# TensorE's program on eight cores: one channel sum 21 products later, two sums and the row transposes 6 to 9 products later

## The chip, the cores and the metric

The kernel runs on all 8 cores of one Trainium2 chip. Each core has five engines that run their own programs: TensorE (PE, matrix products), VectorE (DVE), ScalarE (ACT), GpSimd (POOL) and SyncE (SP, which here only issues loads and stores). The metric is the device time of the slowest core, in microseconds (us). All cores run the same program on different slices of the data; they don't wait for each other.

## What is computed

```python
def reference(x, W_base, b_base, W_router, b_router, lora_A, lora_B):   # x: 2 x 2048 x 2048
    xn = layernorm(x)                            # over the last axis
    q  = transpose(xn, (2, 0, 1))                # per position: 2 rows of 2048 channels
    scores = einsum('lnc,lmc->lnm', q, q) / sqrt(2048)     # 2 x 2 for each position
    s  = xn + transpose(einsum('lnm,lmc->lnc', softmax(scores), q), (1, 2, 0))
    logits = xn @ W_router.T + b_router          # 8 experts
    h  = einsum('bsd,edr->bser', xn, lora_A)     # rank 16
    f  = xn @ W_base.T + b_base \
         + einsum('bser,bse,ero->bso', h, sparsemax(logits), lora_B)
    return x + s * silu(f)
```

The scores of a position need sums over all 2048 channels of both rows: of the products of row 0 with the difference of the rows, and of the squared difference.

## The kernel before, in words

A core owns 512 channels of both rows (8 tiles of 128 tokens) and half of the positions. It normalises and transposes its own 8 tiles, and multiplies them by 8 blocks of weights (ob 0 to 7) for two halves of its tokens (tb 0 and 1): 16 groups, f = 0 to 15. Group f is `base(f, first, end)`, which makes three fp16 products (L1337 to L1339) for each of 16 steps k, and `lora(f)`, three more products (L1347 to L1349), whose last one tells ScalarE that the group is finished. ScalarE's `gate(f)` (L679) then reads the group's bank. There are three banks, so `base(f)` from f = 3 on waits for `gate(f - 3)`.

For the scores each core also reads the other 24 tiles of channels, 32 in all. For a pair of tiles VectorE's `stats` and GpSimd's `pair_factors` make the factors of the layer norm, VectorE's `products` (L991 to L1000) and ScalarE's `diff_squared` (L668) the terms, and GpSimd's `fold(r)` (L497) adds two pairs of tiles in two steps. TensorE's channel sum `reduce(r)` (L1301) adds the folded tiles over their 128 channels: two products for the first step of the fold and two for the second, into 4 x 32 rows of the bank `red`; each waits for its step of the fold, and the last one counts up `s_red`. r runs from 0 to 7, so "the fourth channel sum" is `reduce(3)`.

After `reduce(7)` ScalarE's `dots_copy` copies the sums out, TensorE's row transposes `dots()` (L1310) turn them, and VectorE's `weights_of_entries` (L967 to L983) makes the weights of the 2 x 2 softmax. VectorE comes to it after `weights_lo(6, 1)` (L903), and then does the last stage for 16 groups in a row: `difference` (L1006), `half_s` (L1014), `times_gate` (L1022) and `add_x` (L1030, in part on GpSimd, L513).

SyncE issues every load and store from one list, in order, and waits ahead of each where the destination is still in use. The left half of each tile goes into a ring of 10 slots, and `load_own(t)` (L268) waits for whoever used slot t - 10 last:

```python
if before // 2 % 2 == 0:
    sp.wait_ge(s_fold, 2 * (before // 4) + before % 2 + 1)
else:
    sp.wait_ge(s_red, before // 4 + 1)
```

By this `load_own(24)` and `load_own(25)` wait for `reduce(3)`, `load_own(28)` and `load_own(29)` for `reduce(4)`, and `load_own(22)`, `(23)`, `(26)`, `(27)`, `(30)` and `(31)` for steps of a fold. The list around them reads `load_own(22)`, `(23)`, `(24)`, `load_w(5, 0)`, `load_w(5, 1)`, `load_own(25)`, `load_rest(24)` to `(27)`, `load_own(26)`, `load_rest(28)`, `load_own(27)`, `(28)`, `(29)`, `load_rest(29)`, `load_own(30)`, `(31)`, `load_w(6, 0)`, `load_rest(30)`, `(31)`. `load_rest` (L276) brings the right half of a tile, `load_w` (L282) half a block of weights; each is 512 KB.

TensorE's own order is written out by hand, as are those of the other engines:

Of the kernel before, what the change touches and what calls it, by code (L numbers as in the profile page):

```python
# [15 lines left out]
def build(nc, x_nat, w_t, a_t, r_t, lora_b, bias_t, b_router, x_t, out_t):  # L16
# [8 lines left out]

    TILES, P, L = x_nat.shape
    OB, _, KB, _ = w_t.shape
    PAIRS = TILES // 2
    C = PAIRS * P
# [29 lines left out]
    with ExitStack() as ctx:  # L59
# [132 lines left out]
        def own_cols(t):  # L192
            return xo[:, t % XRING, :]
# [10 lines left out]
        def tp_index(t, k):  # L204
            return NQ * t + k + len([m for m in MIX_AFTER if m <= t])

        def mix_index(tb):
            return NQ * MIX_AFTER[tb] + tb


        def pieces(b):
            return 4 if b < 2 else 2

        def pieces_before(b):
            return sum(pieces(k) for k in range(b))
# [19 lines left out]
        def z_bank(f, half=None):  # L235

            return z[f % ZBANKS] if f < GROUPS - 1 or half != 1 else tp[(tp_index(OWN, 0) + 1) % TPBANKS]

        def half_cols(half):
            return slice(0, CH) if half is None else slice(half * CH // 2, (half + 1) * CH // 2)  # L240
# [991 lines left out]
        def _(pe):  # L1232
# [46 lines left out]
            def total(b):  # L1279
                nonlocal totals  # L1280
                pe.wait_ge(s_ssq, 3 + 3 * (b + 1))
                bank_read()
                totals += 1
                mm(sums[:, 2 + 3 * b:5 + 3 * b], ones[:, :], ssq[:, 3 + 3 * b:6 + 3 * b], start=True, stop=True)\
                    .then_inc(s_sum, 1)
# [9 lines left out]
            def reduce(r):  # L1295

                for n in range(2):
                    pe.wait_ge(s_fold, 2 * r + n + 1)
                    for h in range(HL // CH):
                        row = Q * (HL // CH * n + h)  # L1300
                        last = mm(red[row:row + Q, :], ones[:, 0:Q], own_cols(4 * r + 2 + n)[:, h * CH:(h + 1) * CH],  # L1301
                                  start=(r == 0), stop=(r == PAIRS // 2 - 1))
                last.then_inc(s_red, 1)

            def dots():
                i = tp_index(OWN, 0)
                pe.wait_ge(s_lo, i)
                pe.wait_ge(s_rows, 1)
                for b in range(CH // P):
                    last = nc.tensor.transpose(tp[i % TPBANKS][:, b * P:(b + 1) * P], dots_rows[:, b * P:(b + 1) * P],  # L1310
                                               ident[:, :])
                last.then_inc(s_dots, 1)
# [8 lines left out]
            def base(f, first=0, end=KB, half=None):  # L1321

                ob, tb = groups[f]
                w = ob % WRING
                tiles = range(TPB * tb, TPB * (tb + 1)) if half is None else range(TPB * tb + 2 * half, TPB * tb + 2 * half + 2)
                cols = slice(tiles[0] * P, (tiles[-1] + 1) * P)
                out = z_bank(f, half)[:, cols.start - tb * CH:cols.stop - tb * CH]
                if first == 0 and f >= ZBANKS:
                    pe.wait_ge(s_g, f - ZBANKS + 1)
                for k in range(first, end):  # L1330
                    if k % 4 == 0:
                        pe.wait_ge(s_lo, tp_index(tiles[-1], k // 4) + 1)
                    if k % (KB // pieces(ob)) == 0:
                        pe.wait_ge(s_wlo, pieces_before(ob) + pieces(ob) * k // KB + 1)
                    ks = slice(k * P, (k + 1) * P)

                    mm(out, w_hi[:, w, ks], yt_hi[:, k, cols], start=(k == 0 and (half != 1 or f == GROUPS - 1)), stop=False)  # L1337
                    mm(out, w_hi[:, w, ks], yt_lo[:, k, cols], start=False, stop=False)  # L1338
                    mm(out, w_lo[:, w, ks], yt_hi[:, k, cols], start=False, stop=False)  # L1339

            def lora(f, half=None):

                ob, tb = groups[f]
                cols = half_cols(half)
                w, out = ob % WRING, z_bank(f, half)[:, cols]
                pe.wait_ge(s_lo, mix_index(tb) + 1)
                mm(out, b_hi[:, w, :], hwt_hi[:, tb, cols], start=False, stop=False)  # L1347
                mm(out, b_hi[:, w, :], hwt_lo[:, tb, cols], start=False, stop=False)
                mm(out, b_lo[:, w, :], hwt_hi[:, tb, cols], start=False, stop=True).then_inc(s_z, 1)  # L1349
# [85 lines left out]
            lora(4)  # L1435
            base(5, 0, 12)
            total(4)
            reduce(3)
            base(5, 12, 16)
            lora(5)  # L1440
            base(6, 0, 16)
            lora(6)
            base(7, 0, 12)
            total(5)
# [8 lines left out]
            total(6)  # L1453
            base(10, 6, 8)
            reduce(5)
            base(10, 8, 12)
            reduce(6)
            reduce(7)
            base(10, 12, 14)
            dots()  # L1460
            base(10, 14, 16)
            lora(10)
            base(11, 0, 16)
            lora(11)
            total(7)
# [58 lines left out]
```

## Time and profile before

| what | value |
|---|---|
| time, median of 3 runs | 264.72 us (263.98 to 266.06) |
| time of the profiled execution | 264.48 us |
| its span, core 5, the slowest | 262.7 us |
| spans of the cores | 256.7 to 262.7 us |
| busy: PE, DVE, ACT, POOL | 236.3, 227.4, 163.0, 138.7 us |
| read from memory, written | 47.78 MB, 4.19 MB |

The rest of this text takes times from the start of the span of one core, core 5 where none is named. A product's record on TensorE is longer than the distance to the next one, because products overlap: the distance is what counts.

### The profile page before, as it was taken

What the parts mean: (1) busy time and instruction counts of PE and PEld (TensorE: products, weight loads), DVE (VectorE), ACT (ScalarE), POOL (GpSimd) and SP (SyncE); (2) the same over time, 40 slices, a digit from 0 to 9 for tenths busy, and PEclk for the clock granted to TensorE, in tenths of its full rate; (3) what the DMA queues carried; (4) which work ended last, traced back from release to release, by engine and by line L of the source; (5) the groups of instructions that cost most, each with busy time, mean ns of one, the idle gap of its engine ahead of it and who ended that gap; (6) DMA issues with size and microseconds to landing.
All of it is one profiled execution on the core that took longest, in us unless ns stands there. A gap on an engine that the chain in (4) does not pass through costs nothing.

```text
span 262.7 us, 4349 instructions; the slowest of 8 cores (256.7 to 262.7 us)
## 1 busy us (share of the span) xinstructions
PE 236.3 (90%) x1488; PEld 138.6 (53%) x1488; DVE 227.4 (87%) x388; ACT 163.0 (62%) x276; POOL 138.7 (53%) x227
## 2 busy tenths in 40 slices
PE   0387999999999999899979999999969999999990
PEld 0266888889866636344424444444414444444780
DVE  0789999899899969899997796996659999999996
ACT  1079978887967878979779897985363504110100
POOL 2240044278300844549286938789479619299440
PEclk9999999999999999999999999999999999999996
DMA  5999949999899999999979989994004042681563
GB/s 102 289 272 329 272 100 219 223 258 228 318 211 152 259 299 262 200 231 216 256 231 178 357 208 246 220 301 151 0 0 122 0 156 84 210 273 40 138 225 120
DMA packets 17302, 52.26 MB, mean 199 GB/s; under 512 B 2176, under 2 KB 2688, under 8 KB 17280
## 3 DMA queue, kind: packets, MB, share of 16 engines
q1 hardware_dynamic: 17280, 51.99, 73.5%
q8 instruction: 12, 0.20, 0.3%
q14 instruction: 10, 0.08, 0.2%
HBM read 47.78 MB, written 4.19 MB: 198 GB/s over the span
## 4 chain that ended last, share of the span: by engine, by line
DVE 31%; PE 24%; DMA 24%; issue 7%; POOL 4%; DVEq 4%; ACT 3%; SPq 2%; ACTq 0%
DMA xr<-x_nat 24%; DVE xo L1014 9%; PE z L1337 4%; PE z L1338 4%; PE z L1339 4%; DVE w_lo L903 4%; PE hb L1265 4%; PE tp L1245 4%; DVE xo L1006 3%; DVE bn L855 2%; POOL xo L497 2%; PE hb L1267 2%; PE red L1301 2%; DVEq L857 2%; DVE xo L1000 1%
## 5 line engine op out<-in xcount | busy, mean ns | idle before, releaser
L1337 PE MATMUL z<-yt_hi,w_hi 128*128 128x512 f16 (+1 forms) x288 | 100.7, 350 | 0.0
L1339 PE MATMUL z<-yt_hi,w_lo 128*128 128x512 f16 (+1 forms) x288 | 100.6, 349 | 0.0
L1338 PE MATMUL z<-yt_lo,w_hi 128*128 128x512 f16 (+1 forms) x288 | 100.6, 349 | 0.0
L497 POOL TENSOR_TENSOR xo<-xo 128x1024 f32<-128x1024 f32 x16 | 37.6, 2362 | 38.2 <-DVE xo L993 17.9
L1337 PEld LDWEIGHTS z<-yt_hi,w_hi 128*128 128x128 f16 x288 | 28.6, 99 | 27.5 <-issue 3.4
L1339 PEld LDWEIGHTS z<-yt_hi,w_lo 128*128 128x128 f16 x288 | 28.2, 98 | 25.4
L1338 PEld LDWEIGHTS z<-yt_lo,w_hi 128*128 128x128 f16 x288 | 28.2, 98 | 23.9
L855 DVE BATCH_NORM_STATS2 bn<-xo 128x6 f32<-128x512 f32 x50 | 31.6, 673 | 9.9 <-DMA xo<-x_nat 9.8
L855 DVE BATCH_NORM_STATS2 bn<-xr 128x6 f32<-128x512 f32 x50 | 31.9, 679 | 4.1 <-DMA xr<-x_nat 4.0
L679 ACT ACTIVATE g<-z,bias,unscale 128x512 f32<-128x512 f32 (+1 forms) x16 | 11.9, 755 | 30.0 <-PE z L1349 29.9
L467 POOL TENSOR_SCALAR ve<-mv 128x2 f32<-128x2 f32 (+1 forms) x20 | 6.3, 317 | 45.7 <-DVE mv L858 43.5
L903 DVE SCALAR_TENSOR_TENSOR w_lo<-w_raw,scale,w_hi 128x1024 f16<-128x1024 f32 (+1 forms) x20 | 24.8, 1248 | 2.6 <-ACT w_hi L607 2.6
L513 POOL TENSOR_TENSOR xo<-xo,xr 128x512 f32<-128x512 f32 x11 | 16.4, 1505 | 18.2 <-DMA xr<-x_t 10.2
L1014 DVE SCALAR_TENSOR_TENSOR xo<-xo,hp 128x256 f32<-128x256 f32 x32 | 25.7, 842 | 0.0
L1265 PE MATMUL hb<-a_hl,yt_hi 128*128 128x272 f16 x128 | 23.6, 279 | 1.9 <-DVE a_hl L882 1.0
L607 ACT ACTIVATE w_hi<-w_raw,scale 128x1024 f16<-128x1024 f32 (+1 forms) x20 | 19.1, 970 | 9.4 <-DVE scale L874 9.4
L998 DVE SCALAR_TENSOR_TENSOR xo<-xo,rstd 128x1024 f32<-128x1024 f32 x12 | 16.9, 1409 | 7.2 <-ACT xo L663 7.2
L1267 PE MATMUL hb<-a_hl,yt_lo 128*128 128x136 f16 x128 | 22.9, 223 | 0.0
L507 POOL TENSOR_TENSOR xo<-yt_hi,yt_lo 128x512 f32<-128x512 f16 x16 | 21.8, 1393 | 1.2 <-PE red L1301 1.2
L913 DVE TENSOR_TENSOR yt_lo<-tp,yt_hi 128x512 f16<-128x512 f32 x32 | 20.2, 672 | 1.2 <-ACT yt_hi L647 1.1
L647 ACT ACTIVATE yt_hi<-tp 128x512 f16<-128x512 f32 x32 | 17.5, 592 | 4.7 <-PE tp L1245 4.6
L668 ACT ACTIVATE xo<-xo 128x1024 f32<-128x1024 f32 x16 | 16.5, 1048 | 5.5 <-DVE xo L1000 4.2
(136 smaller groups left out, 398.6 us busy)
## 6 DMA issues: line engine op xcount, KB each, us to landing
xo<-x_nat SPq DMA_DIRECT2D x32, 512.0 KB, 10.0
xr<-x_nat SPq DMA_DIRECT2D x32, 512.0 KB, 11.6
w_raw<-w_t SPq DMA_DIRECT2D x16, 512.0 KB, 12.8
xr<-x_t SPq DMA_DIRECT2D x16, 256.0 KB, 4.9
out_t<-xo SPq DMA_DIRECT2D x15, 256.0 KB, 2.7
g<-a_t SPq DMA_DIRECT2D x2, 512.0 KB, 11.5
b_pre<-lora_b SPq DMA_DIRECT2D x1, 320.0 KB, 6.6
out_t<-xo SPq DMA_DIRECT2D x2, 128.0 KB, 1.9
```

What stands on the lines that cost most here:

```text
L497: q.tensor_tensor(second, second, first, ALU.add).then_inc(s_fold, 1)
L507: q.tensor_tensor(final(f)[1], yt_hi[:, ob, tokens(tb)], yt_lo[:, ob, tokens(tb)], ALU.add)\
L607: a(w_hi[:, b % WRING, part], w_raw[:, b % RAWRING, part], ACT.Copy, scale=scale[:, 2 + b:3 + b])\
L855: v.bn_stats(bn[:, slot, c, :], chunks(t, CH)[c])
L903: v.scalar_tensor_tensor(out=w_lo[:, b % WRING, part], in0=w_raw[:, b % RAWRING, part], scalar=one, in1=w_hi[:, b % WRING, part], op0=ALU. ...
L913: v.tensor_tensor(yt_lo[part], tp[i % TPBANKS][:, :].rearrange("p (k r) -> p k r", k=4), yt_hi[part], ALU.subtract).then_inc(s_lo, 1)
L1014: v.scalar_tensor_tensor(out=y, in0=d, scalar=hp[:, n * OB + ob:n * OB + ob + 1], in1=y, op0=ALU.mult, op1=ALU.add).then_inc(s_s, 1)
L1265: mm(hb[:, 0:2 * AUG], yt_hi[:, k, t * P:(t + 1) * P], a_hl[:, k, :, :].rearrange("p h r -> p (h r)"), start=(k == 0), stop=False)
L1267: last = mm(hb[:, 0:AUG], yt_lo[:, k, t * P:(t + 1) * P], a_hl[:, k, 0, :], start=False, stop=(k == KB - 1))
L1337: mm(out, w_hi[:, w, ks], yt_hi[:, k, cols], start=(k == 0 and (half != 1 or f == GROUPS - 1)), stop=False)
L1338: mm(out, w_hi[:, w, ks], yt_lo[:, k, cols], start=False, stop=False)
L1339: mm(out, w_lo[:, w, ks], yt_hi[:, k, cols], start=False, stop=False)
```

## The change

Only TensorE's program changes; no instruction is added or taken away. `reduce(3)` moves behind the last four steps of group 5, its `lora(5)` and the first two steps of group 6, which is 12 + 3 + 6 = 21 products. `reduce(6)` and `reduce(7)` move behind six more products of group 10. `dots()` moves behind the last two steps of group 10 and `lora(10)`, nine products.

```diff
             total(4)
-            reduce(3)
             base(5, 12, 16)
             lora(5)
-            base(6, 0, 16)
+            base(6, 0, 2)
+            reduce(3)
+            base(6, 2, 16)
             lora(6)
...
             reduce(5)
-            base(10, 8, 12)
+            base(10, 8, 14)
             reduce(6)
             reduce(7)
-            base(10, 12, 14)
-            dots()
             base(10, 14, 16)
             lora(10)
+            dots()
             base(11, 0, 16)
```

## Rows read from the trace of the kernel before

**Rows 1.** Chain of waits, 125 to 200 us: start us, us, what.
```profile
131.17 2.37 POOL xo L497
...
133.58 1.08 PE red L1301 x4
...
134.68 0.33 SPq L268
...
137.36 12.71 DMA xr<-x_nat
...
163.99 14.74 DMA xr<-x_nat
```

**Rows 2.** Timeline of VectorE: start us, us, line, operation, tiles, count, [idle before].
```profile
163.36 1.29 DVE L855 BATCH_NORM_STATS2 bn<-xo 128x6 f32<-128x512 f32 x2 [1.75 <-DMA xo<-x_nat]
...
178.76 1.29 DVE L855 BATCH_NORM_STATS2 bn<-xr 128x6 f32<-128x512 f32 x2 [1.04 <-DMA xr<-x_nat]
...
197.63 2.17 DVE L903 SCALAR_TENSOR_TENSOR w_lo<-w_raw,scale,w_hi 128x1024 f16<-128x1024 f32 x1
199.72 0.16 DVE L967 TENSOR_SCALAR dsb<-tp 128x16 f32<-128x16 f32 x1
...
258.80 0.75 DVE L1022 SCALAR_TENSOR_TENSOR xo<-xo,g 128x256 f32<-128x256 f32 x2
```

**Rows 3.** Timeline of TensorE around reduce(3), core 5.
```profile
129.73 0.38 PE L1337 MATMUL z<-yt_hi,w_hi 128*128 128x512 f16 x1
129.95 0.38 PE L1338 MATMUL z<-yt_lo,w_hi 128*128 128x512 f16 x1
...
130.59 1.05 PE L1301 MATMUL red<-xo,ones 128*32 128x512 f32 x4
133.58 1.05 PE L1301 MATMUL red<-xo,ones 128*32 128x512 f32 x4 [1.94 <-POOL xo L497]
134.57 0.39 PE L1337 MATMUL z<-yt_hi,w_hi 128*128 128x512 f16 x1
```

**Rows 4.** Timeline of TensorE: reduce(4) and the first product of group 8.
```profile
156.81 1.06 PE L1301 MATMUL red<-xo,ones 128*32 128x512 f32 x8
157.80 0.39 PE L1337 MATMUL z<-yt_hi,w_hi 128*128 128x512 f16 x1
...
161.05 0.38 PE L1337 MATMUL z<-yt_hi,w_hi 128*128 128x512 f16 x1
```

**Rows 5.** Timeline of SyncE: start us, us to the last issue's end, line, tiles, count.
```profile
133.56 1.45 SPq L268 DMA_DIRECT2D xo<-x_nat  x2
...
137.36 5.82 SPq L276 DMA_DIRECT2D xr<-x_nat  x4
...
153.33 5.41 SPq L268 DMA_DIRECT2D xo<-x_nat  x3
```

**Rows 6.** Windows: busy us of the engines, then PEclk, DMA share, GB/s.
```profile
134.00:135.00 1.00, 1.00 (x6) 0.21 (x3) 0.93 (x2) 1.00 (x3) 0.60 (x2) 1.00 0.28 53
...
136.10:143.00 6.90, 6.90 (x34) 3.13 (x33) 6.57 (x11) 5.15 (x10) 5.00 (x15) 1.00 0.90 160
143.00:150.00 7.00, 7.00 (x34) 3.23 (x33) 3.76 (x4) 6.10 (x13) 5.58 (x9) 1.00 0.98 332
150.00:158.00 8.00, 8.00 (x43) 3.50 (x42) 7.33 (x7) 7.84 (x16) 3.30 (x2) 1.00 0.88 236
```

**Rows 7.** Timeline of ScalarE: gate(5), and the second half of gate(15).
```profile
159.68 0.76 ACT L679 ACTIVATE g<-z,bias,unscale 128x512 f32<-128x512 f32 x1
...
256.58 0.56 ACT L679 ACTIVATE g<-tp,bias,unscale 128x256 f32<-128x256 f32 x1 [5.00 <-PE tp L1349]
```

**Rows 8.** Timeline of TensorE around reduce(7) and dots().
```profile
194.10 1.05 PE L1301 MATMUL red<-xo,ones 128*32 128x512 f32 x4 [0.86 <-POOL xo L497]
196.41 1.05 PE L1301 MATMUL red<-xo,ones 128*32 128x512 f32 x4 [1.26 <-POOL xo L497]
197.40 0.39 PE L1337 MATMUL z<-yt_hi,w_hi 128*128 128x512 f16 x1
...
198.70 0.60 PE L1310 MATMUL tp<-ident,haug 128*128 128x128 f32 x4
```

**Rows 9.** Timeline of TensorE on core 1, the two halves of reduce(3).
```profile
131.83 1.05 PE L1301 MATMUL red<-xo,ones 128*32 128x512 f32 x4
133.41 1.05 PE L1301 MATMUL red<-xo,ones 128*32 128x512 f32 x4 [0.53 <-POOL xo L497]
```

**Rows 10.** Spans and mean granted clock of two of the cores.
```profile
core 1: 260.5 us, clock 0.997
...
core 5: 262.7 us, clock 0.992
```

## The prediction

> **What bounds the kernel now.** I read the spans of the cores first (core 5 is the slowest), then the chain of waits, then the timelines of the engines that the chain names.
>
> The chain ends in VectorE's last stage. From `weights_of_entries` at 199.72 us VectorE has something to do until the end [rows 2]: in the timeline no idle time longer than 0.3 us stands between that row and the last products with the gate at 258.80. TensorE is not late for this stage. Its last product lets ScalarE make the second half of the last gate at 256.58, done at 257.14 [rows 7], and VectorE comes to use it at about 258.80 + 0.75/2 = 259.18 [rows 2]. So TensorE could end 2.0 us later at no cost, and a microsecond that TensorE wins in its stream is worth nothing by itself. A change in TensorE's order matters only through what other engines wait for from it: the `s_red` count, on which loads wait, and `dots()`.
>
> Ahead of 199.72 the chain runs through loads [rows 1]: the second step of fold 3 at 131.17, the second half of `reduce(3)` at 133.58, SyncE's `load_own(24)` at 134.68, and then 12.71 us for `load_rest(24)` to land; later 14.74 us for `load_rest(30)`. The reader should see that `reduce(3)` is a link of this chain, as a releaser of SyncE's list and not as work of TensorE.
>
> **Part 1, `reduce(3)` 21 products later, on TensorE.** One product costs the distance to the next: 0.22 us from the first two rows of [rows 3], and more finely (161.05 - 157.80)/15 = 0.217 from the 15 products that end group 7 [rows 4]. Before, TensorE spends from 130.59 to 134.57 = 3.98 us on `reduce(3)`: the first half alone, 1.94 us idle until GpSimd's fold is done, the second half [rows 3]. After, it gets there at 130.59 + 21 x 0.217 = 135.14, when the fold (131.17 + 2.37 = 133.54 [rows 1]) is 1.6 us old. Then both halves go together, as `reduce(4)` does in 157.80 - 156.81 = 0.99 us [rows 4]. TensorE wins 3.98 - 0.99 = 2.99 us here.
>
> It can't keep them. `base(8)` starts at 161.05 [rows 4] and waits for `gate(5)`, which ScalarE finishes at 159.68 + 0.76 = 160.44 [rows 7], in its own order behind work that depends on loads. TensorE would come to it at 161.05 - 2.99 = 158.06, stand for 2.4 us, and keep 0.6 us; none, if the gate moves by 0.6 us or more. As TensorE doesn't set the end, I put this term at 0; the cover is the 2.0 us of slack above.
>
> **Part 1, on SyncE.** `load_own(24)` waits for `reduce(3)`. Before, that ended at 133.58 + 1.05 = 134.63, and the issue came at 134.68 [rows 1, 3]. After, it ends at 135.14 + 1.06 = 136.20 (duration from [rows 4]): 1.57 us later. Behind `load_own(24)` in the list stand both halves of weight block 5, `load_own(25)` and `load_rest(24)`, which all move by that much. `load_rest(25)` to `(27)` follow in the same row, the last issued at about 142.8 [rows 5], where it waits for VectorE's statistics; that one need not move.
>
> Does the delay of the issue reach the landing? At this place the queue is nearly empty already: in the microsecond from 134 the DMA engines are busy for 0.28 and move 53 GB/s [rows 6], since `load_own(23)` went out only at 133.56 [rows 5]. So 1.57 us without a new load are mostly lost to the stream, less what `load_own(23)` still fills. Later the engines are busy (share 0.90 at 160 GB/s, then 0.98 at 332), so nothing is made up there. From 150 to 158 us the share is 0.88 at 236 GB/s, and some can be [rows 6].
>
> Against it stands a gain further on: `reduce(4)` stands ahead of `base(8)`, so TensorE reaches it 2.99 us earlier, at about 153.82. `load_own(28)` and `(29)`, which wait for it (it ends at 157.80 [rows 4], and the row of three issues that begins at 153.33 runs to 158.74 [rows 5]), and `load_rest(29)` behind them, can go out up to 2.9 us earlier, which fills the queue between 155 and 158.
>
> The bounds of this term on core 5: at worst the whole 1.57 us reach `load_rest(30)` and with it the end. At best the queue recovers so well that `load_rest(30)` lands earlier than now; VectorE stands only 1.04 us for it [rows 2], so the gain ends at -1.04. I take +1.0: nearer to the worst end, because `load_own(27)`, for which VectorE stands 1.75 us at 163.36 [rows 2], is queued behind the lost time and ahead of the loads that gain.
>
> A rule that speaks for the good end: the Trainium skill, HBM Reference, section Specifications (TRN2), gives an effective bandwidth of about 358 GB/s per core when both cores of a pair stream. The rate of 236 GB/s from 150 to 158 us lies below it [rows 6]; by the page alone an estimate of the recovery is 1.57 us x 160 GB/s = 0.25 MB at 358 - 236 = 122 GB/s, some 2 us, and this term would be 0. The rate of 160 GB/s at a share of 0.90 [rows 6] disagrees with it, so the sum above goes by the rows.
>
> **Part 2, the last two sums 6 products later.** Before, TensorE stands 0.86 and 1.26 us for the two steps of fold 7 [rows 8]. Six products, 1.30 us, are put ahead of these waits. The second half of `reduce(7)` still starts when the fold ends, at 196.41, and nothing that ScalarE or GpSimd waits for moves. TensorE wins 1.3 us of its own stream, worth nothing, as shown. Cost 0.
>
> **Part 3, `dots()` 9 products later.** Before, six products stand between `reduce(7)` and `dots()` (197.40 to 198.70 [rows 8]). After, the six of `base(10, 14, 16)` and the three of `lora(10)` do: 197.40 + 9 x 0.217 = 199.35, against 198.70: 0.65 us later, done at 199.35 + 0.60 = 199.95. VectorE doesn't come to it before `weights_lo(6, 1)` is finished, at 197.63 + 2.17 = 199.80, and starts at 199.72, overlapping its end [rows 2]. So 0.65 us become 199.95 plus a signal, less 199.72: +0.3 us on the path that sets the end. Bounds: 0.2 (no time for the signal) and 0.65 (no cover by `weights_lo`). Everything of VectorE's last stage is queued behind this wait.
>
> **Sum.** 0 + 1.0 + 0 + 0.3 = +1.3 us: the profiled execution's 264.48 (a span of 262.7 and 1.8 around it) would become 265.8. It stands 0.24 below the median, which becomes 266.0. This is less than 1% (2.65 us), about what a measurement of this kernel can tell from no change.
>
> **The other cores** must not overtake core 5. Where fold 3 comes earlier, the sum is delayed by more. On core 1 `reduce(3)` starts at 131.83 and ends at 133.41 + 1.05 = 134.46 [rows 9]; after, at 131.83 + 4.55 + 1.06 = 137.44: 2.98 us later. Its span is 260.5 [rows 10], and 260.5 + 2.98 + 0.3 = 263.8 stays below core 5's 262.7 + 1.3 = 264.0, just so.
>
> **The rivals.**
> - *The queue recovers* (0.27). The earlier `load_own(28)`, `(29)` and `load_rest(29)` make up the lost time. For it: the unfilled rate from 150 to 158 us [rows 6]. Against: the order in the queue, above. With 0 instead of 1.0 it gives 264.72 + 0.3 = 265.0; with the best bound 264.72 - 1.04 + 0.3 = 264.0. The page named above would give the 265.0.
> - *Slower by over 1%* (0.14). The full 2.98 us of the cores whose fold isn't late fall on the slowest core. The place is SyncE's wait ahead of `load_own(24)`; it decides if a core within 0.6 us of the slowest has fold 3 done before its TensorE is, as core 1 nearly has [rows 9], and the whole delay reaches the landing. The price is 2.98 + 0.65 at most: 268.3. For it: on six of the eight cores the idle time between the halves of `reduce(3)` is below 0.9 us, as on core 1 [rows 9]. Against: the slowest core is slow because its loads, and so its fold, are late, which shortens the delay.
> - *Faster by over 1%* (0.04). TensorE's 2.99 + 1.3 us would have to reach the end. The 2.4 us at `gate(5)` and the 2.0 us of slack at the end speak against it. The price would be up to 4.3 us: 260.4.
> - *It doesn't do what it says*: the fold is still not done when TensorE comes. It has 1.6 us to spare on core 5, so I leave this at 0.01, with a time like the forecast's.
>
> **How the numbers follow.** Forecast, +1.3, with its own range from +0.3 (no time lost in the queue) to +2.2 (1.57 + 0.65): 0.54; recovery 0.27; slower 0.14; faster 0.04; not as it says 0.01. The range must reach from the recovery's best end, 264.0, to part of the slower case. With 0.3 below for the spread of the runs, it is 263.7 to 267.8, and leaves out the faster case and the dearer part of the slower one. Within 1% are forecast, recovery and the last rival, 0.82.
>
> **What the profile after would show.** Right: no idle time ahead of `reduce(3)` on core 5, eight products of it in one row of 1.06 us; `load_own(24)` issued 1 to 3 us later against `load_own(23)`; a new idle time of about 2 us ahead of `base(8)`, released by `gate(5)`; idle time ahead of `reduce(6)` and `(7)` shorter by 1.3 us in sum; VectorE's L967 standing for TensorE's L1310 by 0.2 to 0.3 us. Wrong: `load_rest(24)` or `(30)` landing no later than before (the queue had cover), VectorE with idle time in the last stage (TensorE does set the end), or L967 as early after `weights_lo` as now. What would upset it most is a shift of the cores' shares of the memory against each other, since each core's loads move by another amount.

## The result, and the profile after

The changed kernel takes 267.24 us (median of 13 runs) against 265.41 us of the kernel before in the same series (13 runs). The ratio is 1.0059, with a 95% interval of 1.0032 to 1.0086: +1.57 us (0.85 to 2.28), slower by less than 1%. Ratios here and below leave out executions in which the cores of a die had a lower granted clock than the others, so they don't follow from the medians, which contain them.

The spans of the cores after (core 4 is the slowest, and is meant where none is named):

```profile
core 0: 257.6 us, clock 0.996
core 1: 263.8 us, clock 0.988
core 2: 258.5 us, clock 0.992
core 3: 264.1 us, clock 0.983
core 4: 264.5 us, clock 0.990
core 5: 258.9 us, clock 0.996
core 6: 258.2 us, clock 0.995
core 7: 264.1 us, clock 0.989
```

TensorE's timeline after, which answers to [rows 3, 4, 8]:

```profile
136.53 1.06 PE L1301 MATMUL red<-xo,ones 128*32 128x512 f32 x8
...
162.76 0.39 PE L1337 MATMUL z<-yt_hi,w_hi 128*128 128x512 f16 x1 [3.13 <-ACT g L679]
...
163.81 0.63 PE L1338 MATMUL z<-yt_lo,w_hi 128*128 128x512 f16 x1
164.23 0.63 PE L1339 MATMUL z<-yt_hi,w_lo 128*128 128x512 f16 x1
...
196.88 2.44 PE L1301 MATMUL red<-xo,ones 128*32 128x512 f32 x16
201.20 0.60 PE L1310 MATMUL tp<-ident,haug 128*128 128x128 f32 x4
```

`reduce(3)` now runs in one piece of 1.06 us with no idle time ahead of it. The row of 16 is `reduce(6)` and `reduce(7)`. What TensorE won at `reduce(3)` it gives back at `base(8)`, where it stands 3.13 us for `gate(5)`; then the distance of the products is 0.42 us for a while (163.81 to 164.23), twice the usual one.

SyncE's timeline after, which answers to [rows 5]:

```profile
133.51 4.46 SPq L268 DMA_DIRECT2D xo<-x_nat  x2
138.02 0.91 SPq L282 DMA_DIRECT2D w_raw<-w_t  x2
...
154.92 3.14 SPq L268 DMA_DIRECT2D xo<-x_nat  x3
```

The first row holds `load_own(23)` and `load_own(24)`. From the start of one to the end of the other it takes 4.46 us, where it took 1.45: 3.0 us of new waiting, and the two halves of weight block 5 behind it go out at 138.02, where they went out at 135.05 on core 5 before.

The same loss in three other timelines, ScalarE, GpSimd and VectorE, first after:

```profile
147.88 1.06 ACT L595 ACTIVATE junk<-w_raw 128x1024 bf16<-128x1024 f32 x1 [4.08 <-DMA w_raw<-w_t]
...
161.95 0.76 ACT L679 ACTIVATE g<-z,bias,unscale 128x512 f32<-128x512 f32 x1
...
152.53 2.36 POOL L497 TENSOR_TENSOR xo<-xo 128x1024 f32<-128x1024 f32 x1 [2.31 <-ACT xo L668]
...
184.91 1.07 POOL L467 TENSOR_SCALAR ve<-mv 128x2 f32<-128x2 f32 x1
...
165.23 1.29 DVE L855 BATCH_NORM_STATS2 bn<-xo 128x6 f32<-128x512 f32 x2 [2.02 <-DMA xo<-x_nat]
190.79 1.29 DVE L998 SCALAR_TENSOR_TENSOR xo<-xo,rstd 128x1024 f32<-128x1024 f32 x1 [3.53 <-ACT xo L663]
199.48 2.17 DVE L903 SCALAR_TENSOR_TENSOR w_lo<-w_raw,scale,w_hi 128x1024 f16<-128x1024 f32 x1
201.84 0.18 DVE L967 TENSOR_SCALAR dsb<-tp 128x16 f32<-128x16 f32 x1 [0.19 <-PE tp L1310]
```

and then before, on core 5:

```profile
145.59 1.06 ACT L595 ACTIVATE junk<-w_raw 128x1024 bf16<-128x1024 f32 x1 [0.76 <-DMA w_raw<-w_t]
...
183.13 0.21 POOL L467 TENSOR_SCALAR ve<-mv 128x2 f32<-128x2 f32 x1 [0.18 <-DVE mv L858]
...
188.96 1.28 DVE L998 SCALAR_TENSOR_TENSOR xo<-xo,rstd 128x1024 f32<-128x1024 f32 x1 [2.46 <-ACT xo L663]
```

They are to be read as a chain. ScalarE stands 4.08 us for weight block 5 in `squares(5, 0)`, before 0.76; `diff_squared(9)`, behind it in ScalarE's order, is late; the second step of fold 4 stands 2.31 us for it; SyncE's `load_own(27)` waits for that step and goes out at 154.92 instead of 153.33 [rows 5]; VectorE stands 2.02 us for it and takes it up at 165.23 instead of 163.36 [rows 2], 1.87 us later. From there VectorE has no idle time over 0.3 us until 187.26, and wins back 1.1 us, as it no longer stands for `load_rest(30)` (1.04 us before [rows 2]): it begins that tile's statistics at 179.50, 0.74 us later than before. GpSimd wins nothing back. It starts on the factors of `load_own(27)`'s pair of tiles at 169.32 (167.45 before), has no idle time from 173.43 on, and comes to `pair_factors(15)`, the last ones, at 184.91. Before, it was at them at 183.13 and stood 0.18 us for VectorE's statistics. ScalarE and behind it VectorE wait for these factors (the row at 190.79; before, 188.96, 1.83 us earlier), and the last stage begins at 201.84 instead of 199.72. From there to the end it takes 264.5 - 201.84 = 62.7 us, before 262.7 - 199.72 = 63.0: what is lost is lost ahead of L967.

### The profile page after: what moved, and what is told of

Read it like the earlier page. It is cut to its first block, busy times and chain, and to the rows that moved or that the text cites. A ratio compares the mean times of both kernels' runs of the same rounds, so it can differ in the third digit from the quotient of the medians.

```text
span 264.5 us, 4349 instructions; the slowest of 8 cores (257.6 to 264.5 us)
## 1 busy us (share of the span) xinstructions
PE 236.3 (89%) x1488; PEld 139.0 (53%) x1488; DVE 225.8 (85%) x388; ACT 162.9 (62%) x276; POOL 140.4 (53%) x227
## 4 chain that ended last, share of the span: by engine, by line
DVE 40%; PE 21%; DMA 14%; POOL 7%; issue 7%; DVEq 6%; ACT 2%; SPq 2%; POOLq 0%
DVE xo L1014 8%; DVE bn L855 7%; PE z L1337 5%; PE z L1338 5%; PE z L1339 5%; DMA xo<-x_nat 5%; DMA g<-a_t 5%; DVE w_lo L903 5%; DMA xr<-x_nat 4%; DVE xo L1006 3%; POOL xo L497 3%; DVE yt_lo L913 2%; DVEq L857 2%; DVE xo L1000 2%; POOL rsq L471 1%
## 5 line engine op out<-in xcount | busy, mean ns | idle before, releaser
L467 POOL TENSOR_SCALAR ve<-mv 128x2 f32<-128x2 f32 (+1 forms) x20 | 8.1, 406 | 46.5 <-DVE mv L858 45.1
L998 DVE SCALAR_TENSOR_TENSOR xo<-xo,rstd 128x1024 f32<-128x1024 f32 x12 | 16.0, 1331 | 6.3 <-ACT xo L663 6.1
L663 ACT ACTIVATE xo<-xo,off,rstd 128x1024 f32<-128x1024 f32 x12 | 14.7, 1233 | 9.3 <-POOL off L486 9.3
```

## The experiments

The theory of the loads: the late `reduce(3)` holds SyncE's list up, and the loads behind it set the time. Two rivals: the theory of the row transposes (`dots()` nine products later), and the theory of TensorE. The second has the chain of waits of the changed kernel on its side:

```profile
162.04 0.68 ACT g L679
162.76 0.39 PE z L1337
...
196.94 2.37 PE red L1301 x16
199.31 0.32 PE z L1337
201.36 0.45 PE tp L1310 x4
202.09 0.59 DVE arg L969
```

As printed, it leads from the row transposes back along TensorE, without a break, to `gate(5)`.

**Only the fourth sum moved.**

```diff
-            reduce(3)
             base(5, 12, 16)
             lora(5)
-            base(6, 0, 16)
+            base(6, 0, 2)
+            reduce(3)
+            base(6, 2, 16)
```

> Only reduce(3) moves, 21 products later; the last sums and the row transposes stay. Theory of the loads (load_own(24) and all behind it in SyncE's list wait for reduce(3)): nearly the whole loss, +1.2 to +1.6 us, a ratio of 1.005 to 1.006; VectorE stands about 2 us for load_own(27) near 165 us on the slow cores. Theory of the row transposes (dots() 9 products later sets the loss): +0, a ratio of 1.000. Theory of TensorE (its new wait for gate(5) and the low clock behind it make it late for reduce(7)): the same loss as the changed kernel, and TensorE is busy, not waiting, ahead of reduce(7).

Measured: ratio 1.0082 (1.0047 to 1.0117). The loss is there without the rest of the change: about 2.2 us (1.2 to 3.1). The middle lies above the expected 1.005 to 1.006, but by size the run can't be told from the whole change, 1.0059.

**Only the last sums and the row transposes moved.**

```diff
-            base(10, 8, 12)
+            base(10, 8, 14)
             reduce(6)
             reduce(7)
-            base(10, 12, 14)
-            dots()
             base(10, 14, 16)
             lora(10)
+            dots()
```

> Only reduce(6), reduce(7) and dots() move. Theory of the loads: +0.2 to +0.3 us, a ratio of 1.001, since VectorE is busy with weights_lo(6, 1) until shortly before dots() ends. Theory of the row transposes: the whole loss, +1.6 us, 1.006. Theory of TensorE: 0 or a gain, since the 1.3 us of products fill its wait for fold 7; down to 0.995.

Measured: 1.0026 (0.9977 to 1.0075). The interval holds the 0.3 us of the first theory and excludes no theory's number but the largest gain. The trace is finer. TensorE and VectorE of the slowest core:

```profile
196.51 1.05 PE L1301 MATMUL red<-xo,ones 128*32 128x512 f32 x4 [1.21 <-POOL xo L497]
199.45 0.60 PE L1310 MATMUL tp<-ident,haug 128*128 128x128 f32 x4
...
197.73 2.17 DVE L903 SCALAR_TENSOR_TENSOR w_lo<-w_raw,scale,w_hi 128x1024 f16<-128x1024 f32 x1
200.09 0.17 DVE L967 TENSOR_SCALAR dsb<-tp 128x16 f32<-128x16 f32 x1 [0.19 <-PE tp L1310]
```

VectorE stands 0.19 us for the row transposes; before, it began 0.08 us ahead of the modelled end of `weights_lo` [rows 2]. So their move costs 0.27 us where they are late (0.19 + 0.08), and TensorE still stands 1.21 us for fold 7.

**The changed kernel with `gate(5)` early.**

```diff
+            gate(5)
             squares(5, 0)
             squares(5, 1)
             diff_squared(8)
...
             diff_squared(11)
-            gate(5)
```

> The changed kernel, with gate(5) put ahead of squares(5, 0) in ScalarE's program, so that base(8) finds it done. Theory of the loads: TensorE's idle time of 3.1 us ahead of base(8) and the stretch at half clock behind it go away, but the time stays, a ratio of 1.004 to 1.008, since TensorE then stands as much longer for fold 7. Theory of TensorE: the loss goes, 1.000 or below.

Measured: 1.0054 (1.0026 to 1.0082), the loss of the changed kernel. On the slowest core, TensorE and then VectorE:

```profile
172.39 0.39 PE L1337 MATMUL z<-yt_hi,w_hi 128*128 128x512 f16 x1 [2.20 <-ACT g L679]
...
196.70 1.05 PE L1301 MATMUL red<-xo,ones 128*32 128x512 f32 x4 [0.99 <-POOL xo L497]
...
163.68 1.29 DVE L855 BATCH_NORM_STATS2 bn<-xo 128x6 f32<-128x512 f32 x2 [1.46 <-DMA xo<-x_nat]
200.28 0.17 DVE L967 TENSOR_SCALAR dsb<-tp 128x16 f32<-128x16 f32 x1 [0.18 <-PE tp L1310]
```

The idle time ahead of `base(8)` is gone; part of it comes back one group later, at `base(9)`. The stretch of wide products is gone too (granted clock 1.00 from 158 to 176 us). TensorE now has 0.99 us to spare ahead of the second half of `reduce(7)`, and the time is the same. This goes against the theory of TensorE. The chain above hides a break in its row of 16: one by one, these products show 0.4 us in which the second half of `reduce(7)` stands for fold 7 in the changed kernel too (GpSimd ends it at 193.52 + 4.69 = 198.21, and the sum's last weights are loaded at 198.3). So nothing that held TensorE up at `base(8)` reached the end. Behind the fold TensorE released VectorE by 0.19 us, which is the move of the row transposes.

**SyncE's wait alone.** The kernel before, all engines in their old order, and one more wait:

```diff
+            sp.wait_ge(s_z, 6)
             load_own(24)
             load_w(5, 0)
```

The kernel's lines behind it are numbered one higher. It was run twice. First:

> The kernel before, TensorE's order untouched; SyncE alone waits, ahead of load_own(24), also for lora(5) (s_z at 6), which ends about 3.2 us after reduce(3). So load_own(24) and all loads behind it go out as late as in the changed kernel, or 0.5 us later, and nothing else changes. Theory of the loads: the loss of the changed kernel without dots(), +1.3 to +2.0 us, a ratio of 1.005 to 1.008. Theory of the row transposes and theory of TensorE: 1.000, since TensorE has its old order.

Measured: 0.9976 (0.9948 to 1.0004). But the chip of this run gave all cores a granted clock of about 0.81 from some 120 us on, in the kernel before too, whose median there was 284.67 us. Windows of the slowest core, with the granted clock as the third number from the end:

```profile
60.00:100.00 40.00, 38.83 (x300) 26.62 (x298) 35.28 (x69) 29.15 (x48) 17.95 (x36) 1.00 0.90 244
130.00:200.00 70.00, 70.00 (x278) 29.02 (x277) 50.62 (x80) 49.69 (x85) 44.29 (x65) 0.81 0.59 179
```

And in VectorE's timeline its wait for the last gate:

```profile
280.09 0.42 DVE L1023 SCALAR_TENSOR_TENSOR xo<-xo,g 128x256 f32<-128x256 f32 x1 [6.27 <-ACT g L680]
```

TensorE is busy for 70.00 of 70 us, and VectorE stands 6.27 us for its last result. There TensorE sets the end, and late loads cost nothing. It says nothing of the loss at full clock. The second time, on the chip of the first runs:

> The kernel with SyncE's extra wait alone, again, since in its first run the granted clock of all cores fell to 0.81 and TensorE became the bound. At a granted clock near 1: theory of the loads: +1.3 to +2.0 us, a ratio of 1.005 to 1.008, with VectorE's L967 as late on the slow cores as in the changed kernel less 0.2 us, and no idle time of TensorE ahead of base(8) beyond 1 us. Theory of the row transposes and theory of TensorE: 1.000.

Measured: 1.0105 (1.0039 to 1.0171). On the slowest core ScalarE, VectorE and TensorE:

```profile
150.03 1.06 ACT L596 ACTIVATE junk<-w_raw 128x1024 bf16<-128x1024 f32 x1 [3.55 <-DMA w_raw<-w_t]
...
156.60 1.29 DVE L856 BATCH_NORM_STATS2 bn<-xr 128x6 f32<-128x512 f32 x2 [6.26 <-DMA xr<-x_nat]
...
166.09 0.39 PE L1338 MATMUL z<-yt_hi,w_hi 128*128 128x512 f16 x1 [2.14 <-ACT g L680]
200.75 1.05 PE L1302 MATMUL red<-xo,ones 128*32 128x512 f32 x4 [1.26 <-POOL xo L498]
```

With no instruction of TensorE moved, the loss is there, with ScalarE's wait for the weights and VectorE's for the right half of tile 24. TensorE waits at `base(8)` here too (2.14 us, where at most 1 was expected): that wait follows from `gate(5)`, which the loads delay, and not only from TensorE coming early. This run isolates the cause: the wait of SyncE alone makes the loss. Its size is only roughly that of the change, as the added wait was expected to end up to 0.5 us later than the moved sum, and the interval is wide.

**The fourth sum by 39 and by 15 products.** The same edit as the first, with `reduce(3)` behind `base(6, 0, 8)`, or straight behind `lora(5)`. On the chip at the low clock:

> Only reduce(3) moves, by 39 products, 3.9 us more than in the changed kernel. Theory of the loads: load_own(24) goes out at about 140 us instead of 136, the queue runs dry, and most of the 3.9 us come on top, +4 to +5.5 us, a ratio of 1.015 to 1.021. Theory of TensorE and theory of the row transposes: as with 21 products, 1.000 to 1.008, as TensorE wins the same 3.0 us.

> Only reduce(3) moves, by 15 products instead of 21. It ends 0.3 us later than before where fold 3 is late (as on core 5 of the profile before) and 1.7 us later where it is early. Theory of the loads: about half of the loss, +0.3 to +1.0 us, a ratio of 1.001 to 1.004. Theory of TensorE: the wait for gate(5) stays within 0.5 us of that after 21 products, so the loss stays as with 21, 1.005 or more.

Measured there: 1.013 (1.0077 to 1.0183) for 39, 0.9966 (0.9932 to 1.0000) for 15. With 39 there is a loss even where TensorE sets the end; by which wait it gets there was not followed. On the other chip:

> Only reduce(3) moves, by 39 products, again at a granted clock near 1 if the chip gives it. Theory of the loads: +4 to +5.5 us, a ratio of 1.015 to 1.021. Theory of TensorE and theory of the row transposes: as with 21 products, 1.000 to 1.008.

> Only reduce(3) moves, by 15 products, again at a granted clock near 1 if the chip gives it. Theory of the loads: about half of the loss, +0.3 to +1.0 us, a ratio of 1.001 to 1.004. Theory of TensorE: as with 21 products, 1.005 or more. Theory of the row transposes: 1.000.

Measured: 1.0195 (1.0098 to 1.0293, from three executions) for 39, 1.0014 (0.9982 to 1.0046) for 15. SyncE and VectorE of the slowest core with 39:

```profile
140.37 0.33 SPq L268 DMA_DIRECT2D xo<-x_nat  x1
...
154.76 1.28 DVE L855 BATCH_NORM_STATS2 bn<-xr 128x6 f32<-128x512 f32 x2 [6.68 <-DMA xr<-x_nat]
```

So the loss grows with the place of the sum: 1.0014, then 1.0082, then 1.0195 at 15, 21 and 39 products. The intervals of 15 and 39 lie apart; that of 21 lies between them and overlaps with that of 39. A theory in which TensorE's order of products matters by itself has no reason for the last step; the loads have. The run with 15 speaks against it once more: TensorE stands 2.70 us at `base(8)` there, and its granted clock is 0.50 from 160 to 163 us, nearly as in the changed kernel, and the time is that of the kernel before within 0.5%.

**SyncE's list altered.** Weight block 5 and `load_rest(24)` ahead of `load_own(24)`, in the changed kernel and in the kernel before:

```diff
-            load_own(24)
             load_w(5, 0)
             load_w(5, 1)
-            load_own(25)
             load_rest(24)
+            load_own(24)
+            load_own(25)
```

> The changed kernel, with SyncE's list altered: load_w(5, 0), load_w(5, 1) and load_rest(24) ahead of load_own(24), so that only load_own(24) and (25) stand behind reduce(3). Theory of the loads: ScalarE no longer stands some 4 us for the weight block 5, fold 4 and load_own(27) come as before, and the loss shrinks to the 0.3 us of dots(): a ratio of 0.999 to 1.002. Theory of the row transposes and theory of TensorE: the loss stays, 1.006.

> The kernel before, with SyncE's list altered as in the earlier run: load_w(5, 0), load_w(5, 1) and load_rest(24) ahead of load_own(24). Theory of the loads: three loads go out about 1 us earlier, straight behind load_own(23), and fill the microsecond in which the DMA engines were busy for 0.28; a gain of 0 to 1 us, a ratio of 0.996 to 1.000, unless load_own(24) and (25), now later in the queue, hold VectorE up (then up to 1.004). The other theories: 1.000.

> The kernel before with load_w(5, 0), load_w(5, 1) and load_rest(24) ahead of load_own(24) in SyncE's list, again, at a granted clock near 1 if the chip gives it. Theory of the loads: a gain of 0 to 1 us, a ratio of 0.996 to 1.000, since three loads go out about 1 us earlier and fill the gap behind load_own(23); up to 1.004 if VectorE now stands for load_own(24). The other theories: 1.000.

Measured: the changed kernel with this list 1.0077 (1.0011 to 1.0143), against the first theory's number (0.999 to 1.002), though the interval still reaches it. The kernel before with this list: 0.9986 (0.9956 to 1.0016) at the low clock, 1.0039 (1.0004 to 1.0073) on the other chip. The edit was not the clean relief it was meant to be. In the kernel before with the altered list, on the slowest core, ScalarE stands for the left half of tile 23, whose load the three added ones now follow at once:

```profile
139.52 1.06 ACT L626 ACTIVATE junk<-xo 128x1024 bf16<-128x1024 f32 x1 [3.52 <-DMA xo<-x_nat]
```

Before, that wait was 1.62 us, and it feeds `row_squares(23)`, `pair_factors(11)` and fold 4. The new order trades one late load for another. That this wait is the whole cost wasn't shown. Against the kernel before with the same list, the change costs about 0.4% (1.0077/1.0039), with an uncertainty of some 0.7%, so this pair decides between no theories.

## Why the prediction came out as it did

The sum, +1.3 us, lies inside the measured 0.85 to 2.28, and each part has the sign that was forecast. Two of its sizes and one of its links were off. That the sum came out near is in part luck: the delay that it started from was nearly twice as long.

- **What bounds the kernel.** It held: what is lost ahead of L967 reaches the end, since the last stage takes 62.7 us after and 63.0 before, and TensorE's gains bring nothing. It holds at a granted clock near 1 alone: at 0.81 TensorE sets the end.
- **Part 1 on TensorE, put at 0.** It wins its time at `reduce(3)` and stands at `base(8)`, 3.13 us where 2.4 were worked out, because `gate(5)` moved as well, from 160.44 to 161.95 + 0.76 = 162.71. The low clock behind the wait was not foreseen. It is covered: without it the loss is the same, 1.0054.
- **Part 1 on SyncE, put at +1.57 for the issue and +1.0 for the end.** This is the term that was mis-sized. The issue of `load_own(24)` moved by 3.0 us on the slowest core, as worked out for core 1 [rows 9] and kept for the dear rival. The slowest core of the profile before had a fold 3 that was late against TensorE [rows 3], and I had sized the term on it. On the slowest core after, fold 3 ends at the same 133.5 us, but TensorE comes to the sum's old place at 131.90 instead of 130.59, so nearly the whole way of 21 products counts. The delay of the issue alone doesn't give the end either: on core 1 after, whose fold was late, it was 1.36 us (2.81 against 1.45), and the span, 263.8, is only 0.7 us shorter. For the end, +1.0 was put, and measured were 1.57 - 0.27 = 1.3 us in the whole change and about 2.2 (1.2 to 3.1) with `reduce(3)` alone. The end moved by less than the 3.0 us, so part of it was made up, as the rival of the recovering queue had it.
- **The link.** I had the lost time reach the end by `load_rest(30)`. In the changed kernel VectorE has no idle time ahead of that tile's statistics: the queue did recover there, as its rival said. The link is `load_own(27)`, which comes 1.87 us later to VectorE, and after it GpSimd, which makes the factors, has no idle time left to make that up, so that the recovery comes too late. I had named that load for its place in the queue, and not seen that its issue moves too, by weight block 5, ScalarE's `squares(5, 0)` and fold 4. I had moved all loads behind the wait, but not asked who waits for each.
- **Part 2, put at 0.** TensorE's own wait for fold 7 is all that it touches: 0.86 + 1.26 us before [rows 8], 0.4 after. With this part and `dots()` alone, TensorE still stands 1.21 us for the fold.
- **Part 3, put at +0.3.** The rows give 0.27. The timed run, 1.0026 with an interval of 0.5% on either side, is too coarse to show it.

The Trainium skill, HBM Reference, section Specifications (TRN2), gives a share of about 358 GB/s to a core when both cores of a pair stream; by it the prediction estimated that the queue recovers in some 2 us. The loss of 0.85 to 2.28 us excludes the 0.3 us that this leaves. In the next section's windows, apart from the one in which the queue ran dry, the rates lie between 159 and 384 GB/s with the DMA engines busy for 0.97 to 0.99 of the time, so one fixed rate didn't price this gap, and the bounds from rows were the better guide.

## What to carry to other kernels

An instruction that is moved later on an engine with slack costs what its semaphore releases: list who waits for it, and for an issue queue in order everything behind the waiting issue, then each of those loads' users. Size such a delay on all cores; the slowest core of one execution need not be the pattern for the next. And a printed chain of waits that runs through an engine without a break may hide a short wait inside a row of many instructions: look at them one by one, and take that engine's delay away to see if the time moves.

## What the runs showed of the hardware that was not expected

Of two neighbouring cores one is mostly some us faster, and which one changes between executions. After, the four pairs differ by 6.2, 5.6, 5.6 and 5.9 us (spans above); in the profile before, by 3.0, 3.3, 4.8 and 2.9. With 21 products the late loads cost the slower one. Over the executions behind the ratio of `reduce(3)` alone, the median span of the slower core of a pair is 263.0 us against 261.0 before, that of the faster one 257.1 against 257.0, although on the faster cores after the issue of `load_own(24)` is as late (4.44 us for its row on core 5). With 39 products the faster one pays too: 261.9 against 257.2. Windows of core 4 and then of core 5 of the changed kernel, each in its own core's time, 137 to 143 and 158 to 162 us, rate last:

```profile
137.00:143.00 6.00, 6.00 (x34) 2.54 (x27) 5.93 (x10) 5.71 (x13) 4.41 (x12) 1.00 0.41 82
...
158.00:162.00 4.00, 1.63 (x8) 0.55 (x6) 3.77 (x9) 3.94 (x9) 2.03 (x1) 1.00 0.99 159
```

```profile
137.00:143.00 6.00, 6.00 (x30) 2.70 (x29) 5.62 (x11) 5.12 (x12) 4.28 (x14) 1.00 0.98 302
...
158.00:162.00 4.00, 4.00 (x20) 1.82 (x19) 2.00 (x5) 1.75 (x4) 3.59 (x6) 1.00 0.99 384
```

In the first window the slower core's queue has run dry, as its loads go out from 138.02 on (82 GB/s at a share of 0.41). In the second both cores' DMA engines are busy for 0.99 of the time, and move 159 and 384 GB/s. From 150 to 158 us it is the other way round, 333 and 228 GB/s. That the two take the bandwidth from each other was not tested.

TensorE's granted clock fell behind its wait at `base(8)` in the changed kernel:

```profile
163.50:167.00 3.50, 3.50 (x10) 1.24 (x9) 1.77 (x3) 2.11 (x4) 3.00 (x7) 0.52 0.97 377
```

0.52 is nearly the lower of its two levels, 1.2 GHz, for the whole stretch. It came after 3.13 us without a product; after 2.20 us, with `gate(5)` early, the granted clock of 170 to 176 us was 1.00. But on core 6 of the kernel before it was 0.59 from 133 to 136 us, after the first half of `reduce(3)` and 2.15 us without a product, so the length of the wait alone doesn't tell. And the chip itself makes a difference: the same kernel before took 265.05 us as a median on one chip and 284.67 on the other, where the granted clock fell to 0.81.
